# Whole-key units from the second block on, sixteen plain rounds, transposes ahead of the energies and normed rows on GpSimd

**Profiler page.** How to read it: one execution, slowest core, us unless ns; L and a number is a source line. 1 busy time by engine, 2 the same in 40 slices (tenths; PEclk the granted TensorE clock), 3 DMA queues, 4 the chain that set the end, 5 groups by cost and what they waited for, 6 DMA issues and landing times.

```text
span 758.4 us, 12536 instructions
## 1 busy us (share of the span) xinstructions
PE 588.0 (78%) x4514; PEld 279.6 (37%) x4514; DVE 550.0 (73%) x1522; ACT 574.8 (76%) x365; POOL 517.1 (68%) x679
## 2 busy tenths in 40 slices
PE   6998788697896786987788765756766669677994
PEld 3665524232343342333333221112322223226883
DVE  2677578776678767897967788867787889763255
ACT  3675587989998867888777776999997899970441
POOL 1002599899996656787867696999667788641364
PEclk9998869799999988998999696899898989797998
DMA  8500010100000000000000700000000000000500
GB/s 311 176 1 2 1 56 1 36 21 2 1 5 12 12 4 9 8 5 8 4 2 12 292 12 0 8 1 4 4 12 12 10 9 12 1 9 8 150 19 29
DMA packets 14109, 24.33 MB, mean 32 GB/s; under 512 B 1296, under 2 KB 11058, under 8 KB 13024
## 3 DMA queue, kind: packets, MB, share of 16 engines
q1 hardware_dynamic: 12640, 20.63, 8.0%
q0 software_dynamic: 1408, 2.91, 1.1%
HBM read 16.79 MB, written 7.37 MB: 32 GB/s over the span
## 4 chain that ended last, share of the span: by engine, by line
PE 36%; DVE 33%; POOL 12%; issue 11%; ACT 6%; DVEq 1%; DMA 1%; POOLq 0%; SPq 0%; ACTq 0%
PE ps L891 13%; DVE front L1420 11%; POOL front L585 11%; ACT front L1150 5%; PE ps L740 3%; PE ps L1062 3%; PE ps L1052 2%; DVE back L1238 2%; PE ps L692 2%; PE ps L721 2%; PE ps L902 2%; DVE back L1265 2%; DVE rec L1478 2%; PE ps L731 1%; DVE sw L147 1%
## 5 line engine op out<-in xcount | busy, mean ns | idle before, releaser
L585 POOL TENSOR_SCALAR front<-k,q 128x512 f32<-128x512 f32 (+1 forms) x571 | 438.1, 803 | 109.6 <-PE ps L891 99.0
L1150 ACT ACTIVATE front<-front 128x4096 f32<-128x4096 f32 x128 | 457.7, 3609 | 59.7 <-DVE front L1420 33.8
L891 PE MATMUL ps<-front,cst 128*32 128x512 f32 x2048 | 286.2, 670 | 37.5 <-ACT front L1150 29.8
L1420 DVE TENSOR_SCALAR front<-ps,q 128x512 f32<-128x512 f32 (+1 forms) x293 | 220.5, 801 | 21.3 <-PE ps L891 15.5
L891 PEld LDWEIGHTS ps<-front,cst 128*32 128x32 f32 x2048 | 55.0, 117 | 147.0 <-issue 96.2
L1094 ACT ACTIVATE back<-back,mn 128x320 f32<-128x320 f32 (+1 forms) x128 | 62.6, 537 | 31.6 <-DVE mn L1238 31.6
L1238 DVE CUSTOM_DVE_ANT_0 back<-ps,back 128x320 f32<-128x320 f32 (+1 forms) x128 | 54.1, 468 | 14.6 <-PE ps L692 13.3
L547 POOL TENSOR_SCALAR y_all<-y_all,mvs,lny 128x128 f32<-128x128 f32 x15 | 11.7, 792 | 60.1 <-DVEq L1392 59.8
L1454 DVE COPY ptm<-ps 128x512 f32<-128x512 f32 x32 | 22.0, 688 | 35.1 <-PE ps L902 34.5
L692 PE MATMUL ps<-conv 32*128 32x320 f32 (+1 forms) x256 | 42.2, 503 | 5.5 <-DVE mn L1238 5.3
L1265 DVE COPY back<-ps 128x512 f32<-128x512 f32 x48 | 33.1, 689 | 17.3 <-PE ps L731 10.6
(11 more groups left out here) (147 smaller groups left out, 662.8 us busy)
## 6 DMA issues: line engine op xcount, KB each, us to landing
back<-in_w SPq DMA_DIRECT2D x2, 2048.0 KB, 10.5
xbuf<-rec SPq DMA_DIRECT2D x1, 2720.0 KB, 21.1
back<-in_top SPq DMA_DIRECT2D x2, 1024.0 KB, 6.1
back<-in_bottom SPq DMA_DIRECT2D x2, 1024.0 KB, 6.0
front<-xbuf SPq DMA_DIRECT2D x2, 720.0 KB, 7.2
back<-in_inner SPq DMA_DIRECT2D x1, 1280.0 KB, 10.2
back<-in_b SPq DMA_DIRECT2D x1, 1280.0 KB, 15.7
xT<-in_xT SPq DMA_DIRECT2D x4, 256.0 KB, 6.0
```

The costliest lines, as they stand in the source:

```text
L585: last = nc.gpsimd.tensor_scalar(ring[u % DEPTH][:, at + lo:at + hi], k4[:, img * L + k0 + lo:img * L + k0 + hi], q4[:, m:m + 1], 1.0, ALU ...
L891: last = nc.tensor.matmul(bank(to)[c * U:(c + 1) * U, :], c_("wa", U - QPG - QPG * row, 2 * U - QPG - QPG * row), ring[t % DEPTH][:, at:at ...
L1150: nc.scalar.activation(ring[t % DEPTH], ring[t % DEPTH], ACT.Tanh).then_inc(h_ready, 1)
L1420: last = nc.vector.tensor_scalar(ring[u % DEPTH][:, at + lo:at + keys], ps[:, base + k0 + lo:base + k0 + keys], q4[:, m:m + 1], None, ALU.add)
```

**Timings so far.**

| what | value |
|---|---|
| median of 3 runs | 755.99 us (755.61 to 756.29) |
| the profiled execution's own time | 760.21 us |
| its span in the profile | 758.4 us |
| busy: TensorE, VectorE, ScalarE, GpSimd | 588.0, 550.0, 574.8, 517.1 us |
| 128 tanh instructions of ScalarE | 457.7 us, mean 3609 ns |
| the first of them starts, the last ends | 93.35 us, 676.05 us |
| idle of GpSimd before its sums, ended by the energies | 99.0 us |

**Reference program.**

```python
x = conv_attention(x)             # 7x7 neighbourhood attention, 8 heads of 16, then a layer norm with ln_g, ln_b
t = to_tokens(x)                  # 2 images of 1024 tokens, 128 channels
n = layernorm(t)
q = n @ Wt; k = n @ Wx            # 32 hidden units
h = tanh(q[:, :, None, :] + k[:, None, :, :] + bh)      # every query with every key of its image
a = softmax(einsum('biju,u->bij', h, Wa[:, 0]) + ba[0])
t = t + einsum('bij,bjd->bid', a, n)
n = layernorm(t)                  # routed by the largest of 8 gate logits, at most CAP tokens an expert
t = t + mixture_of_experts(n)     # 8 experts, 128 -> 512 -> 128
```

**Modification.** Only block 0 is taken in halves of the keys; all others are whole. There are 16 plain rounds (`RS`), which complete image 0, and the 16 late rounds are those of image 1, with new steps. The statistics of rows 4 to 6 are taken in the plain rounds, and GpSimd scales and weighs them ahead of unit 0. The key rows of image 0's second half are made at step 1, those of image 1 at steps 46, 47 and after the last round. In a step TensorE now turns the probabilities ahead of the energies, and VectorE copies them out in the same step instead of the next. The product that gives a block's normed rows goes from VectorE to GpSimd, and what follows it comes one step later.

```diff
-RS = 14
+RS = 16
...
-BEGIN = dict(zip(range(RS, NR), [-5, -3] + [4 + 4 * k for k in range(8)] + [36 + 3 * k for k in range(8)]))
-ROWS_STEPS = (4, 5, 6)
-ENTRY = 1
-NORM_1 = 0
-KEYS_1, TOKENS_2, KEYS_2 = 10, 56, 59
+BEGIN = dict(zip(range(RS, NR), [2, 4] + [6 + 3 * k for k in range(12)] + [42, 44]))
+FIRST = -5
+ROWS_STEPS = (3, 4, 5)
+ENTRY = 8
+KEYS_1, TOKENS_2, KEYS_2 = 1, 46, 47
...
-GROUPS = []
-for _img in range(B):
-    for _half in range(2):
-        for _k in range(BPH):
-            GROUPS.append(Group(_img * BPI + _k, _half, len(GROUPS) and GROUPS[-1].last + 1, CH // 2))
-    for _k in range(BPH, BPI):
-        GROUPS.append(Group(_img * BPI + _k, None, GROUPS[-1].last + 1, CH))
+GROUPS = [Group(0, 0, 0, CH // 2), Group(0, 1, CH // 2, CH // 2)] + [Group(p, None, CH * p, CH) for p in range(1, NB)]
+NEW_KEYS = [0, CH // 2, T // 2]
...
 def sums_at(t):
 
-    img, keys_3 = T // 2, project_step(NB - 1) + 9
-    gate = lambda u: -10 if u < 4 * BPH else KEYS_1 if u < img else KEYS_2 if u < img + 4 * BPH else keys_3
+    gate = lambda u: FIRST if u < NEW_KEYS[1] else KEYS_1 if u < NEW_KEYS[2] else project_step(NB - 1) + 9
     return [u for u in range(T) if max(u - DEPTH + 1, gate(u)) == t]
...
             g = GROUPS[GROUP_AT[u]]
             if g.half is not None:
-                return (0, HL) if n < (6 if g.block < BPI else 4 if late_rows + 2 <= u - 3 <= late_rows + 6 else 5) else (0, 0)
+                return (0, HL) if n < 6 else (0, 0)
...
             normal_rows(1, 0, 4)
+            scale_rows(2, 4, 7)
+            weigh_rows("lng", ALU.mult, 4, 7)
+            weigh_rows("lnb", ALU.add, 4, 7, done=True)
...
+            def normed(p):
+                r = rec[p % 2]
+                pool.wait_ge(sy_ready, p + 1)
+                nc.gpsimd.tensor_scalar(r[:, 0:C], r[:, C:2 * C], mv[:, 0:1], sy[:, :], ALU.subtract,
+                                        ALU.mult).then_inc(xn_ready, 1)
+
...
                 for u in sums_at(t):
                     key_query_sums(u)
-                if t == NORM_1 + 1:
-                    scale_rows(2, 4, 7)
-                    weigh_rows("lng", ALU.mult, 4, 7)
-                    weigh_rows("lnb", ALU.add, 4, 7, done=True)
-                if t == NORM_1 + 4:
+                if t == FIRST + 2:
                     normal_rows(2, 4, 7)
+                p = query_block(t, 6)
+                if p is not None:
+                    normed(p)
...
                 if t == KEYS_1:
-                    pe.wait_ge(n_ready, NG * (RPI + 2))
+                    pe.wait_ge(q_ready, 6)
                     turn_tokens(1, 2)
                     query_columns(1, 3)
-                    key_half(1, 2)
-                if t == NEW_KEYS[1] - DEPTH + 1:
                     pe.wait_ge(dve_sums, NEW_KEYS[1])
-                    nc.tensor.matmul(bank(5), c_("wx4"), xT[:, 512:1024], start=True, stop=True).then_inc(k5_done, 1)
+                    key_half(1, 5)
...
-                p = query_block(t, 7)
+                p = query_block(t, 8)
                 if p is not None:
                     turn_normed(t, p)
...
-                if 0 <= t < T:
-                    energies(t, 0)
                 if turn_at(t):
                     turn_probs_late(*turn_at(t))
                 if 0 <= t < T:
+                    energies(t, 0)
                     energies(t, 1)
...
+                if rho == 14:
+                    dve.wait_ge(y_ready, 6)
+                    row_stats(4, 6)
+                if rho == 15:
+                    dve.wait_ge(y_ready, 7)
+                    row_stats(6, 7)
+                    scale(4, 7, lnh[:, 4:7], lnw[:, 4:7])
+                    dve.sem_inc(ln_scale, 1)
+                    link.end()
...
                 rsqrt_one(nc, link, sy[:, :], sv[:, :], sw[:, :])
+                dve.sem_inc(sy_ready, 1)
                 nc.vector.tensor_copy(r[:, 2 * C + NE:2 * C + NE + 1], c_("ids", p, p + 1))
-                nc.vector.tensor_scalar(r[:, 0:C], r[:, C:2 * C], mv[:, 0:1], sy[:, :], ALU.subtract,
-                                        ALU.mult).then_inc(xn_ready, 1)
                 link.end()
...
-            for t in range(begin(RS), END):
-                if turn_at(t - 1):
-                    turned_late(*turn_at(t - 1))
+            for t in range(FIRST, END):
...
+                if turn_at(t):
+                    turned_late(*turn_at(t))
                 rho = round_at(t, values_step)
```

More of the change, by code:

```diff
@@ L228, in project_step @@
     t = values_step(2 * j + 1) + 3
-    while t - 8 in PEND:
+    while t - 9 in PEND:
         t += 1
@@ L278, in misc_uses @@
     n = sum((sums_step(j) < t) + (spread_step(j) < t) + (project_step(j) < t) for j in range(BS, NB))
-    return n + sum(PEND[p] + 1 + k < t for p in range(NB) for k in (7, 8, 9))
+    return n + sum(PEND[p] + 1 + k < t for p in range(NB) for k in (8, 9, 10))
 def program(nc, cst_d, xT_d, x_d, top_d, inner_d, bottom_d, w1_d, w2_d, b2_d, xbuf_d, out_d):
@@ L354, in program @@
         g1 = pm[:, 0:L // 2]
-        pmh = sb("pmh", [P, BPH, HL])
-        nmh = sb("nmh", [P, BPH])
+        pmh = sb("pmh", [P, 1, HL])
+        nmh = sb("nmh", [P, 1])
         nml = sb("nml", [P, 1])
@@ L409, in program @@
         tT_done, tT_ready = sem("tT_done"), sem("tT_ready")
-        k5_done = sem("k5_done")
         k4_done, k4_ready, q4_done, q4_ready = sem("k4_done"), sem("k4_ready"), sem("q4_done"), sem("q4_ready")
@@ L413, in program @@
         least_ready, pm_ready = sem("least_ready"), sem("pm_ready")
-        xn_ready, oh_ready, slot_ready = sem("xn_ready"), sem("oh_ready"), sem("slot_ready")
+        sy_ready, xn_ready, oh_ready, slot_ready = sem("sy_ready"), sem("xn_ready"), sem("oh_ready"), sem("slot_ready")
         blank_ready, blank_st, ld_b2 = sem("blank_ready"), sem("blank_st"), sem("ld_b2")
@@ L424, in program @@
         dve_chain, pool_chain = sem("dve_chain"), sem("pool_chain")
-        END = T + 13
+        END = T + 14
         middle, late_rows = project_step(11), project_step(NB - 1)
-        SCALES = (NORM_1, NORM_1 + 3, project_step(7) + 1, project_step(7) + 2,
+        SCALES = (FIRST + 3, FIRST + 4,
                   middle + 2, middle + 8, late_rows + 1, late_rows + 4)
@@ L454, in keys_whole @@
             return GROUPS[GROUP_AT[u]].half is None
-        NEW_KEYS = [0, 4 * BPH, T // 2, T // 2 + 4 * BPH]
+        KEYS_NEEDED = [1, 2, 4]
         def pool_part(u, n):
@@ L579, in key_query_sums @@
                 if u in NEW_KEYS:
-                    pool.wait_ge(k4_ready, 1 + NEW_KEYS.index(u))
-                    pool.wait_ge(q4_ready, 1 + NEW_KEYS.index(u))
+                    pool.wait_ge(k4_ready, KEYS_NEEDED[NEW_KEYS.index(u)])
+                    pool.wait_ge(q4_ready, KEYS_NEEDED[NEW_KEYS.index(u)])
                 for n, (at, k0, keys, m, _, _) in enumerate(tiles_of_unit(u)):
@@ L596, in scatter @@
                                              oob_is_err=False).then_inc(scattered[i % 2], 16)
-            for t in range(begin(RS), END):
-                p = query_block(t, 11)
+            for t in range(FIRST, END):
+                p = query_block(t, 12)
                 if p is not None:
@@ L877, in _ @@
             key_half(0, 5)
+            query_key_rows("wqe", 2, 2, q_done)
+            query_key_rows("wqo", 2, 3, q_done)
+            query_key_rows("wk", 2, 4, k_done)
             def energies(t, half):
@@ L889, in energies @@
                 for at, _, keys, _, row, c in (tiles if keys_whole(t) else tiles[half * QPG:(half + 1) * QPG]):
-                    to, at = (half, at + half * HL) if keys_whole(t) else (g.block % 2, at)
+                    to, at = (half, at + half * HL) if keys_whole(t) else (n % 2, at)
                     last = nc.tensor.matmul(bank(to)[c * U:(c + 1) * U, :],
@@ L939, in _ @@
                     if rho == RPI:
+                        pe.wait_ge(k_ready, 3)
+                        pe.wait_ge(q4_ready, 2)
+                    if rho == RPI + 3:
                         pe.wait_ge(q_ready, 8)
+                    if rho == RPI + 4:
                         pe.wait_ge(k_ready, 4)
[L942 to L946, removed]
                     score_pair(rho, 0)
@@ L950, in _ @@
                     score_pair(rho, 1)
-                if t == begin(RS):
+                if t == FIRST:
                     sums(BS - 1)
-                if t == begin(RS) + 1:
+                if t == FIRST + 1:
                     spread(BS - 1)
-                if t == begin(RS) + 2:
+                if t == FIRST + 2:
                     project(BS - 1)
@@ L960, in _ @@
                 if t == ENTRY:
[L961 to L972, removed]
+                    pe.wait_ge(n_ready, NG * (RPI + 3))
+                    query_key_rows("wqe", 3, 2, q_done)
+                    query_key_rows("wqo", 3, 3, q_done)
+                if t == ENTRY + 3:
+                    pe.wait_ge(n_ready, NG * (RPI + 4))
+                    query_key_rows("wk", 3, 2, k_done)
```

(69 more changed lines are left out.)

**After the run.** The kernel now needs 5.3% less time.

| what | before | after |
|---|---|---|
| median | 755.80 us (753.22 to 756.29, 4 runs) | 715.04 us (713.78 to 717.36, 4 runs) |
| ratio, 95% interval | | 0.9471 (0.9435 to 0.9506) |
| span of the profiled execution | 758.4 us | 712.1 us |
| first tanh starts, last tanh ends | 93.35, 676.05 us | 105.07, 627.2 us |
| ScalarE busy in that loop, idle | 502.2, 80.5 us | 494.9, 27.3 us |

The kernel became 5.3% faster. The loop starts 11.7 us later and is 60.6 us shorter: 53.2 us less idle of ScalarE and 7.4 us less work. What follows the loop takes 84.9 us against 82.4. (-11.7 + 60.6 - 2.5 = 46.4, the difference of the spans but for rounding. The profiled execution of the kernel before took 760.21 us, 4.4 above its median, so the spans differ by more than the medians, which lie 40.8 us apart.)

The account below looks back on a forecast made before the run. The coupling of the engines was taken to set the time: first tanh near 107 us, 195 us for 39 units to 359, unit 64 at 415, image 1 257, last tanh near 672, 4 us earlier; 752 us, range 736 to 773.

Parts of the forecast that it names:

- the last tanh end at 672 us: End of the 128-unit loop: last tanh ends near 672 us, 4 us earlier than before.
- The later start: Loop start: rows' statistics and GpSimd row work ahead of unit 0 put the first tanh some 13.5 us later, near 107.
- 5.0 us a unit where the late rounds lie: Units 12 to 51, with 16 late rounds three steps apart: 39 units at 5.0 us, 195 us, to 359.
- image 1 at 257 us: Image 1: 257 us against 265, with no late rounds, less GpSimd work and normed rows off VectorE.
- units 51 to 64 were put at 4.3 us a unit: After the late rounds: 13 units at 4.3 us bring unit 64 to 415 us, against 411 before.
- some 65 us of idle ScalarE: Loop of the kernel before: ScalarE idles some 65 us, so the coupling of the engines sets the time.
- The strongest way to the other side: Dense stretch stays at 5.5 us a unit, TensorE being the limit: 20 us more, 772 us; slower overall given 0.40.

**Why the prediction was wrong.**

The prediction said 752 us within 736 to 773, with a chance of 0.52 for faster; the change made the kernel 40.8 us faster, 715.04 us.

The main cause of the gain, as the runs show it: ScalarE, whose tanh sets the floor, idled 80.5 us in the loop before and 27.3 us after, because TensorE frees the ring of four units in time: GpSimd's idle time for it fell from 99.0 to 33.5 us. Before, TensorE was held by results that stood late in VectorE's order and, going by its timeline, at the start of image 1 by work for late rounds and row norms. Two routes lead there and overlap. With the new layout alone (whole keys, 16 plain rounds, no late rounds in image 1) the kernel took 0.969 of the time before and ScalarE idled 43.7 us; with the changes inside a step alone 0.9537 and 46.2 us; with both 0.9471 and 27.3 us. So 3.1% and 4.6% became 5.3% and not 7.7%: in good part both remove the same idle time.

The prediction had the last tanh end at 672 us; it ended at 627.2, 44.8 earlier. Its steps one by one:

- **The later start was right within 3 us.** A first tanh near 107 us, unit 4 near 129.5 and unit 12 at 164 were forecast; they came at 105.1, 126.7 and 161.9.
- **The step that failed first: 5.0 us a unit where the late rounds lie.** Units 12 to 51 were put at 195 us; they took 173.7, or 4.45 a unit. The kernel before had needed 193.1 us for the same units: its pace of 5.5 us was that of units 32 to 64 alone, and the forecast gave the reordering no gain there. ScalarE worked 4.2 us a unit in that stretch, before as after, and not 4.4 as the prediction read. The cause was sought in TensorE's load (32.0 of 40 us busy); it lay in waits in VectorE's order. There the product that gives a normed row took up to 3.4 us instead of 0.34 beside GpSimd, the copies of turned probabilities stood behind it, and TensorE waited for the copies ahead of its energies. With the normed row alone moved to GpSimd and its followers a step later, the old kernel took 0.9725 of its time; with the transposes ahead of the energies and the copies in the same step alone, 0.979.
- **The step that failed next: image 1 at 257 us.** It took 232.9, with ScalarE busy without a gap. The new layout alone did nearly all of that (235.3). The prediction took 8 us off the 265 without asking what held them. ScalarE was busy for 236.2 of them; 28.5 of the 32 us that went had been lost in units 64 to 79, where the rest of the late rounds and the row norms still held TensorE, and in units 96 to 107, where it waited for normed rows behind the half-key blocks.
- **A small miss the other way:** units 51 to 64 were put at 4.3 us a unit and took 4.5.
- **The idle time was read too small.** The prediction spoke of some 65 us of idle ScalarE in the loop; by the busy times of that stretch it was 80.5. The forecast made the loop 17.7 us shorter; it became 60.6 us shorter, 53.2 of them idle time.
- **The strongest way to the other side**, that the dense stretch would stay at 5.5 us a unit because TensorE was full and not because of the order, was wrong for the same reason. With the old layout and only the changes inside a step, units 32 to 64 took 150.5 us against 175.0, or 4.7 a unit.

In the normed row, step and engine both count. With product and followers put back in the new kernel it took 734.8 us, with the product alone put back 728.0, and with both put back but the factor read from PSUM, so that the product took 0.34 us every time, 729.2. The later step gives back the stretch with late rounds (150.0 us for units 32 to 64 against 166.2); taking the stall away gives back TensorE's clock in image 1 (0.96 against 0.88), which was worth 2.4 us there. On the new layout neither the transposes with their copies nor the normed row does much without the other: 734.8 us with the transposes and copies alone, 726.4 with the normed row alone, 730.6 with neither, 715.0 with both.

With the product alone put back, image 1 took 243 us, and 235 with the followers at their old steps too: at the later step the product was held for 4.65 to 4.86 us in most blocks, against 2.87 to 3.32, and ScalarE then idled 1.5 us a block for the sums behind it. Open is why the later step meets more of GpSimd's work, and why one execution of that kernel took 718 us, at a mean clock of 0.924, and three took 728, at 0.889. Open too is which part of the layout did what in image 1 with the old order inside a step, and why 41.4 us of TensorE's waits for normed rows cost almost nothing there with the new layout. The transposes' place and the copies' place were not tried apart.

**What to carry to other kernels.**

When the busiest engine idles in a pipeline although every other engine has room, don't price the stretch by load: follow one step and ask which result the in-order engine waits for ahead of its main work, and what stands ahead of that result in its maker's order. A short instruction whose mean time is far above its least is the first to look at: here 1.5 us against 0.34, or 24.0 us over 16 products. A wait of an engine is not its price: one kernel had 41.4 us of such waits in image 1 and lost at most 2.4 us by them. And two changes that remove the same idle time don't add, so the idle time of the bottleneck bounds what they can give together.

**What the runs showed of the hardware.**

A VectorE product with its tensors in SBUF was held while GpSimd worked on SBUF: 0.34 us at the least, 2.7 us at the median and 6.63 us at the most with whole-key units, over several GpSimd instructions of 0.9 us on average in a row. The same arithmetic with one operand in PSUM took 0.335 to 0.339 us in all 16 cases. The Trainium skill, page "SBUF — State Buffer", section "SBUF: two separate sides", says that GpSimd and some VectorE instructions (those in a mode with two ports, or with two inputs in SBUF) take a shared pair of ports as an exclusive lock, and that whichever starts first has it for the whole instruction. The trace agrees in that GpSimd kept its pace (the last twelve instructions of the longest case took 0.88 us each, against 0.91 on average in the new kernel) and VectorE's product waited; but it waited for more than one of them. The longest, 6.63 us, ended with the run of GpSimd. Others ended before GpSimd's run did: one of 3.31 us in the same kernel at 477.12 us, in a run that went on to 477.69.

TensorE's clock fell with such a wait. In the kernel with the normed row back on VectorE at its old steps, sixteen energies took 3.64 us right after a wait of 11.54 us, and 1.92 us where the clock was high: its two levels of 1.2 and 2.4 GHz.

```profile
380.69 0.45 PE L913 MATMUL ps<-cst,rec 128*128 128x128 f32 x1 [11.54 <-DVEq L1327]
...
381.06 3.64 PE L886 MATMUL ps<-front,cst 128*32 128x512 f32 x16
```

The granted clock (the first number behind the busy times) before that wait and over it, in which TensorE was busy for 0.46 of 12 us:

```profile
360.00:369.00 9.00, 8.70 (x74) 4.13 (x73) 7.79 (x22) 7.88 (x3) 9.00 (x10) 1.00 0.99 417
369.00:381.00 12.00, 0.46 (x5) 0.18 (x1) 10.86 (x24) 8.61 (x3) 8.74 (x12) 0.60 0.16 63
```
